# Two middle layer norms of a two-layer vision tower: variances by a constant matrix instead of a column, queries scaled on the way out of PSUM

## The chip, the cores and the metric

The kernel runs on all 8 cores of one Trainium2 chip. Each core takes 2 of the 16 images and works alone; nothing is exchanged. The metric is the device time in microseconds (us) of the slowest core. The profile is one execution, and its page shows the slowest core, core 0.

## What is computed

The reference, cut to what matters here (two layers on 38 tokens an image, 256 channels):

```python
t = layernorm-free token embedding of 36 patches + 2 class rows          # (16, 38, 256)
# layer 0: differential attention with 8 heads, then
h = hb + attn0(norm0(t)) @ Wo0                                            # "hc1" once its mean is taken off
f = norm(h) @ (W + disha folded in).T ;  x = h + f                        # "hc2"; first middle norm
# layer 1: causal attention, 16 heads of 16 channels, keys = the 38 tokens of the image
X = norm(x)                                                               # second middle norm
q, k, v = X @ q_w.T, X @ k_w.T, X @ v_w.T
scores = q @ k.T / sqrt(16), masked causally
h3 = xn1 + softmax(scores) @ v @ o_w.T
# routed feed-forward: 4 experts, 256 -> 1024 -> 256, GELU, then a last norm with gamma and beta
```

`norm(x) = (x - mean) / sqrt(var + eps)` over the 256 channels of a token.

## The kernel before

**Layout.** A core holds T = 76 tokens (2 images x 38). From the first projection on, activations are kept turned: the 256 channels lie on 128 partitions in EC = 2 chunks, the 76 tokens along the free dimension (tiles `hc1T`, `xn1T`, `hc2T`, slices of `wide`, 128 columns wide with zeros behind the 76). Everything is float32; a float32 product stands in the trace as two matmul records. There are no loops over tiles: each engine has one hand-written instruction list, and the lists meet at semaphores (`wait("name")` before an instruction, `.then_inc(ev["name"])` on the one that it waits for). So the order on each engine is the order of the code, and an instruction that waits holds everything behind it on its engine.

**A norm in the middle.** The means are already taken out of the weights, so the tokens come centred. ScalarE squares the two chunks (`sq1`, `sq2`). TensorE multiplies with the squares as the stationary operand and one column of 1/256 (`mean_col`) as the moving one (`variance`, L331): 76 variances, each on the partition of its token. ScalarE takes the root (`std1` L705, `std2` L719), VectorE the reciprocal of one column (`rstd1` L886, `rstd2` L899). But the factors are needed along the free dimension, on all partitions, so TensorE multiplies once more, the column as stationary operand spread over 128 columns and an identity as the moving one (`spread`, L326), into PSUM.

**First norm.** The feed-forward product of layer 0 (`turned_product(halves(bank[2]), wf, hc1T)`, L310) is made of the tokens before the norm. ScalarE copies it from PSUM (`ffn_sb` L707), VectorE multiplies it with the spread factors (`ffn_r` L889), adds the residual chunk by chunk (`hc2T` L891) and makes `xn1T` (L892). TensorE meanwhile writes the causal masks into the score banks (L444) and a mean term (L319).

**Second norm.** TensorE makes queries and keys of `hc2T` before the norm (L310 with `wq1`, `wk1`), with the variance between the halves of the queries. ScalarE makes three copies of each key column (`hc2T_rep` L715), which are the stationary operand of the value product (`values`, L466), and copies the queries (`qT` L721). VectorE sums the rows of `wo1` (L896), takes the reciprocal (L899), takes the mean off `wo1` (`nm_o1` L900, L902), makes `rmask` (spread factors x head mask, 128x304, L907) and masks the keys for 4 heads at a time (`km`, L912, two chunks). `scores(c)` (L475) fills the score banks of chunk c; VectorE takes the maxima (`smx` L920) and subtracts them (`prob` L923); ScalarE applies the exponential with the factor of the query's row as its scale (`prob` L734, `scale=rstd2`). The values get the factor of their key: two selection products (L489) bring it onto the value rows (`vscale` L725), and L730 (ScalarE) and L931, L933 (VectorE) apply it. Then TensorE turns the probabilities (L508) and multiplies them with the values (L522).

**GpSimd** is idle in this stretch: its list goes from the splitting of a bias (L1092 to L1096, over before 23 us) to one product for the values of image 0 (`vb` L1104), which waits for ScalarE's `v1` (L730).

## Time and profile before

| | us |
|---|---|
| median of 3 runs | 62.9 (62.5 to 63.33) |
| the profiled execution's own time | 63.14 |
| its span, first to last instruction on core 0 | 61.3 |
| around the span | 1.84 |
| spans of the 8 cores | 59.9 to 61.3 |
| PE, DVE, ACT, POOL busy | 53.5, 27.3, 22.7, 12.7 |

PE is TensorE's matmuls, PEld its loads of the stationary operand, DVE VectorE, ACT ScalarE, POOL GpSimd. A matmul's end is modelled, so PE's busy time says less than the order of its starts. The stretch of the change lies between 25 and 34 us of the span.

### The profile page before, as it was taken

The numbers are of one execution on the slowest core, as the hardware profiler recorded it, in microseconds if no ns is written. First come the engines' busy times: TensorE is split into PE (matmuls) and PEld (weight loads), VectorE is DVE, ScalarE is ACT, GpSimd is POOL, SyncE is SP. The second block draws the span as 40 slices with busy tenths as digits, with TensorE's granted clock in tenths as the row PEclk, the third lists the DMA queues.
The fourth block names the chain that finished last, engine by engine and source line by source line (L and its number), as shares of the span: only waits on it lengthen the run. The fifth ranks groups of instructions, "written<-read, shape, count | busy, mean of one in ns | idle before, by whom it ended". The sixth has DMA issues, their size and how long they took to land.

```text
span 61.3 us, 1251 instructions; the slowest of 8 cores (59.9 to 61.3 us)
## 1 busy us (share of the span) xinstructions
PE 53.5 (87%) x480; PEld 47.2 (77%) x480; DVE 27.3 (45%) x97; ACT 22.7 (37%) x64; POOL 12.7 (21%) x37
## 2 busy tenths in 40 slices
PE   4999359898999799999999999999999999999400
PEld 3786339588896677879868869999999999999300
DVE  1000004949969624156979753689511511000650
ACT  2600000457479453337919233902610110132900
POOL 6920007639408960000004000300000000000000
PEclk9999999999999999999999999999999999999999
DMA  0799999998999999899951000000000000000001
GB/s 0 219 236 220 257 296 320 312 315 298 245 326 305 396 353 337 300 342 332 348 215 49 0 0 0 0 0 11 0 0 0 0 0 0 0 11 0 0 0 54
DMA packets 2550, 9.34 MB, mean 152 GB/s; under 512 B 452, under 2 KB 880, under 8 KB 1776
## 3 DMA queue, kind: packets, MB, share of 16 engines
q1 hardware_dynamic: 2480, 9.19, 48.1%
q8 instruction: 4, 0.07, 0.4%
q10 hardware_dynamic: 64, 0.06, 0.3%
q14 instruction: 2, 0.02, 0.1%
HBM read 9.17 MB, written 0.08 MB: 151 GB/s over the span
## 4 chain that ended last, share of the span: by engine, by line
PE 64%; DVE 14%; DMA 12%; ACT 2%; issue 2%; SPq 1%; DVEq 0%; ACTq 0%
PE psum L612 20%; DMA embed_sb<-in_embed 12%; PE psum L310 8%; PE psum L579 5%; PE psum L301 4%; PE psum L553 3%; PE psum L466 3%; PE psum L319 3%; PE psum L408 2%; DVE prod L838 2%; DVE psum L840 2%; PE psum L326 2%; PE psum L341 2%; PE psum L363 2%; SPq L267 1%
## 5 line engine op out<-in xcount | busy, mean ns | idle before, releaser
L612 PE MATMUL psum<-wide,w_sb 128*128 128x128 f32 (+1 forms) x112 | 14.6, 270 | 0.0
L612 PEld LDWEIGHTS psum<-wide,w_sb 128*128 128x128 f32 x112 | 14.0, 192 | 0.0
L301 PE MATMUL psum<-still 128*128 128x256 bf16 x50 | 8.2, 311 | 0.9 <-POOL still L1045 0.9
L301 PEld LDWEIGHTS psum<-still 128*128 128x128 bf16 x50 | 5.5, 115 | 2.0 <-POOL still L1045 0.9
L579 PE MATMUL psum<-wo_sb,wide 128*76 128x128 f32 x32 | 5.9, 274 | 0.0
L341 PE MATMUL psum<-embed_sb 128*76 128x128 f32 x24 | 3.2, 278 | 1.9 <-DMA embed_sb<-in_embed 1.9
L804 DVE BATCH_NORM_STATS2 stats<-psum 76x6 f32<-76x128 f32 x2 | 0.5, 295 | 8.8 <-PE psum L341 8.8
L341 PEld LDWEIGHTS psum<-embed_sb 128*76 128x76 f32 x24 | 2.6, 147 | 2.3 <-DMA embed_sb<-in_embed 2.3
L758 ACT ACTIVATE wide<-up_b 128x76 f32<-128x76 f32 x6 | 1.5, 264 | 7.0 <-DVE up_b L988 7.0
L988 DVE TENSOR_TENSOR up_b<-psum,b_tok 128x76 f32<-128x76 f32 x5 | 1.2, 238 | 6.4 <-PE psum L612 6.1
L669 ACT ACTIVATE hc0T<-psum 128x76 f32<-128x76 f32 x2 | 0.4, 233 | 9.0 <-PE psum L354 9.0
L310 PE MATMUL psum<-wide,wl_sb 128*128 128x128 f32 x24 | 3.6, 284 | 0.0
L579 PEld LDWEIGHTS psum<-wo_sb,wide 128*76 128x76 f32 x32 | 3.5, 148 | 0.0
L363 PE MATMUL psum<-wqkv_sb,hc0T 128*76 128x128 f32 (+1 forms) x20 | 3.0, 296 | 0.2 <-ACT hc0T L669 0.2
L310 PEld LDWEIGHTS psum<-wide,wl_sb 128*128 128x128 f32 x24 | 3.1, 191 | 0.1
L1012 DVE BATCH_NORM_STATS2 stats<-psum 76x6 f32<-76x128 f32 x2 | 0.5, 295 | 5.2 <-PE psum L579 5.2
L1104 POOL TENSOR_TENSOR vb<-v,const_sb 114x240 f32<-114x240 f32 x1 | 0.6, 617 | 10.2 <-ACT v L730 10.2
L310 PE MATMUL psum<-wide,w_sb 128*128 128x128 f32 x16 | 2.6, 295 | 0.0
L363 PEld LDWEIGHTS psum<-wqkv_sb,hc0T 128*76 128x76 f32 x20 | 2.2, 147 | 0.5 <-issue 0.3
L380 PEld LDWEIGHTS psum<-prod,const_sb 76*76 76x76 f32 x32 | 2.3, 148 | 0.4 <-DVE prod L832 0.4
L380 PE MATMUL psum<-prod,const_sb 76*76 76x64 f32 x32 | 2.4, 234 | 0.2 <-DVE prod L832 0.2
L1043 POOL TENSOR_TENSOR rstd<-var,expo 76x2 f32<-76x2 f32 (+1 forms) x2 | 1.3, 662 | 5.8 <-DVE var L962 5.3
(198 smaller groups left out, 101.5 us busy)
## 6 DMA issues: line engine op xcount, KB each, us to landing
w_sb<-in_w SPq DMA_DIRECT2D x4, 1024.0 KB, 18.6
wl_sb<-in_wl SPq DMA_DIRECT2D x1, 1024.0 KB, 10.6
wo_sb<-in_wo SPq DMA_DIRECT2D x1, 1024.0 KB, 14.7
embed_sb<-in_embed SPq DMA_DIRECT2D x3, 332.0 KB, 6.0
wqkv_sb<-in_wqkv SPq DMA_DIRECT2D x3, 256.0 KB, 6.1
w_sb<-in_w SPq DMA_DIRECT2D x1, 640.0 KB, 8.3
const_sb<-in_const SPq DMA_DIRECT2D x1, 217.5 KB, 5.7
out<-y SPq DMA_DIRECT2D x1, 80.0 KB, 1.7
```

What stands on the lines that cost most here:

```text
L301: mm(o, still[:, :].to_broadcast([P, P]), still[:, :].to_broadcast([P, WARM]), start=not started, stop=not started, skip_group_check=True)
L310: last = mm(dst[j], w[:, c, j * P:(j + 1) * P], x[:, c, :], start=(c == 0), stop=(c == EC - 1))
L319: last = mm(bank[7][:, 0:TP], neg_row_means[:, c:c + 1].to_broadcast([P, P]), x(c), start=False, stop=(stop and c == EC - 1))
L341: last = mm(h0[j], patches_sb[:, c, :], tok_w_sb[:, c, j * P:(j + 1) * P], start=(c == 0), stop=(c == PC - 1))
L363: last = mm(o, hc0T[:, c, :], wqkv_sb[:, i, c, cols], start=(c == 0), stop=(c == EC - 1))
L380: last = mm(s0[:, 0], ident[0:T, 0:T], prod0[0:T, d].rearrange("p n m -> p (n m)"), start=(k == 0), stop=(k == D0 - 1))
L466: last = mm(value_rows[b], keys, wv1[:, c, :], start=(c == 0), stop=(c == EC - 1))
L553: last = mm(unpicked[:, e, :], w1_sb[:, 0, c * NX + e, :], hc3T[:, c, :], start=(c == 0), stop=(c == EC - 1))
L579: last = mm(y_out[c], hT[:, f, 0:T], wo2_sb[:, f, c * P:(c + 1) * P], start=(f == 1), stop=(f == FC - 1), skip_group_check=True)
L612: last = mm(o[:, 0:n], w1_sb[:, f, c * NX + e, :], xm[:, e, c, 0:n], start=(k == 0), stop=(k == NX * EC - 1), skip_group_check=True)
L758: fn(hT[:, f, 0:T], x, ACT.Gelu).then_inc(ev["ff_ready"], 1)
L1043: return tt(dst, x, exponents, ALU.pow)
```

## The change

`mean_mat`, a 128x128 tile whose every element is 1/256, was in the kernel before, written once and read by nothing. Now it is the stationary operand of both variance products and the squares (128x76) are the moving one, so that each of the 128 partitions gets the variances of all 76 tokens. Root and reciprocal then work on 128x76 instead of 76x1 (or 102x1), and the two `spread` products are gone. Further:

- `ffn_r` reads the feed-forward product straight from PSUM; ScalarE's copy is gone.
- VectorE multiplies the queries by the factor as it takes them from PSUM (ScalarE's copy is gone), behind `rmask` and ahead of `km`; the exponential has no scale.
- The three copies of each key column are made by GpSimd and carry the factor (`xn2T_rep`, two products of 128x228), instead of ScalarE's plain copies. So the selection products, `vscale` and the factors on the values are gone. `values(0)` is cut in two: its first chunk ahead of `scores(0)`, its second behind `scores(1)`.
- Taking the mean off `wo1` moves from VectorE to GpSimd, behind these products.
- GpSimd no longer writes `rstd2`, `sq2` and the selection matrices `keysel` near the start of the program.

```diff
+            def variance_everywhere(dst, sq):
+                for c in range(EC):
+                    last = mm(dst, mean_mat[:, :], sq(c), start=(c == 0), stop=(c == EC - 1))
+                return last
@@ tensor
-            variance(bank[6][0:T, 16:17], sq1, T).then_inc(ev["var1_done"], 1)
+            variance_everywhere(variance1, lambda c: sq1[:, c, :]).then_inc(ev["var1_done"], 1)
             turned_product(halves(bank[2]), wf, hc1T, js=(1,)).then_inc(ev["ffn_done"], 1)
-            wait("rstd1_ready")
-            wait("hb0_ready")
-            spread(bank[3][:, 0:TP], rstd1[0:T, :], ident[0:T, 0:TP]).then_inc(ev["r1b_done"], 1)
...
             wait("sq2_ready")
-            variance(bank[6][0:TH, 20:21], sq2, TH).then_inc(ev["var2_done"], 1)
+            variance_everywhere(variance2, lambda c: sq2[:, c, :]).then_inc(ev["root2_in"], 1)
             turned_product(halves(bank[2]), wq1, hc2T, js=(1,)).then_inc(ev["q1_done"], 1)
-            wait("xn1_ready")
+            wait("hb0_ready")
             turned_product(halves(bank[3]), wk1, hc2T, js=(0,))
-            wait("rstd2_ready")
-            both = ident.rearrange("p (b k) -> p b k", b=GB)[0:TH, :, 0:S]
-            spread(bank[6][:, 32:32 + T], rstd2[0:TH, :], both).then_inc(ev["r2b_done"], 1)
             turned_product(halves(bank[3]), wk1, hc2T, js=(1,)).then_inc(ev["k1_done"], 1)
...
             wait("q1_copied")
-            wait("hc2_repeated")
-            values(0).then_inc(ev["v1_done"], 1)
+            wait("xn2_repeated")
+            values(0, (0,))
             scores(0).then_inc(ev["s1_done"], 1)
             scores(1).then_inc(ev["s1_done"], 1)
-            wait("keysel_ready")
-            for b in range(GB):
-                last = mm(value_scale[:, b:b + 1],
-                          keysel[0:TH, b, :, :].rearrange("p j k -> p (j k)"),
-                          rstd2[0:TH, :], start=True, stop=True)
-            last.then_inc(ev["vscale_done"], 1)
-            wait("rmask_ready")
+            wait("xn2_repeated", EC)
+            values(0, (1,)).then_inc(ev["v1_done"], 1)
+            wait("root2_ready")
             values(1).then_inc(ev["v1_done"], 1)
@@ scalar
-            fn(std1[0:T, :], bank[6][0:T, 16:17], ACT.Sqrt, bias=ln_eps[0:T, 0:1]).then_inc(ev["std1_ready"], 1)
-            wait("ffn_done")
-            fn(ffn_sb[:, :, :], chunks(bank[2]), ACT.Copy).then_inc(ev["ffn_copied"], 1)
+            fn(std1[:, :], variance1, ACT.Sqrt, bias=ln_eps[:, 0:1]).then_inc(ev["std1_ready"], 1)
...
-            for c in range(EC):
-                last = fn(hc2T_rep[:, c, :, :, :], hc2T[:, c, 0:T].rearrange("p (b k) -> p b k", b=GB).unsqueeze(2)
-                          .to_broadcast([P, GB, KT, S]), ACT.Copy)
-            last.then_inc(ev["hc2_repeated"], 1)
-            wait("var2_done")
-            fn(std2[0:TH, :], bank[6][0:TH, 20:21], ACT.Sqrt, bias=ln_eps[0:TH, 0:1]).then_inc(ev["std2_ready"], 1)
-            wait("q1_done")
-            fn(qT[:, :, :], chunks(bank[2]), ACT.Copy).then_inc(ev["q1_copied"], 1)
+            wait("root2_in")
+            fn(root2[:, :], variance2, ACT.Sqrt, bias=ln_eps[:, 0:1]).then_inc(ev["root2_ready"], 1)
             fn(junk[:, 0:1], still[:, 0:1], ACT.Exp)
...
-            fn(v1[:, :], value_rows[0], ACT.Copy, scale=vscale[:, 0:1]).then_inc(ev["v1_copied"], 1)
+            fn(v1[:, :], value_rows[0], ACT.Copy).then_inc(ev["v1_copied"], 1)
...
-                fn(x, x, ACT.Exp, scale=rstd2[:, :]).then_inc(ev["p1_ready"], 1)
+                fn(x, x, ACT.Exp).then_inc(ev["p1_ready"], 1)
@@ vector
-            nc.vector.reciprocal(rstd1[0:T, :], std1[0:T, :]).then_inc(ev["rstd1_ready"], 1)
-            wait("r1b_done")
-            wait("ffn_copied")
-            step(tt(ffn_r[:, :, :], ffn_sb[:, :, :], over_chunks(bank[3][:, 0:T]), ALU.mult))
+            nc.vector.reciprocal(rstd1[:, :], std1[:, :]).then_inc(ev["rstd1_ready"], 1)
+            wait("ffn_done")
+            wait("rstd1_ready")
+            step(tt(ffn_r[:, :, :], chunks(bank[2]), over_chunks(rstd1[:, :]), ALU.mult))
...
             step(red(nm_o1[:, :], wo1, AX, ALU.add))
-            wait("std2_ready")
-            nc.vector.reciprocal(rstd2[0:TH, :], std2[0:TH, :]).then_inc(ev["rstd2_ready"], 1)
-            step(ts(nm_o1[:, :], nm_o1[:, :], -1.0 / E, None, ALU.mult))
-            for c in range(EC):
-                last = ts(wo1[:, c, :], wo1[:, c, :], nm_o1[:, c:c + 1], None, ALU.add)
-            last.then_inc(ev["wo1_ready"], 1)
-            wait("r2b_done")
-            tt(rmask[:, :, :], bank[6][:, 32:32 + T].unsqueeze(1).to_broadcast([P, HR, T]),
+            ts(nm_o1[:, :], nm_o1[:, :], -1.0 / E, None, ALU.mult).then_inc(ev["nm_o1_ready"], 1)
+            wait("root2_ready")
+            nc.vector.reciprocal(inv_root2[:, :], root2[:, :]).then_inc(ev["inv_root2_ready"], 1)
+            wait("inv_root2_ready")
+            tt(rmask[:, :, :], inv_root2[:, :].unsqueeze(1).to_broadcast([P, HR, T]),
                hmask.unsqueeze(2).to_broadcast([P, HR, T]), ALU.mult).then_inc(ev["rmask_ready"], 1)
+            wait("q1_done")
+            tt(qT[:, :, :], chunks(bank[2]), over_chunks(inv_root2[:, :]), ALU.mult).then_inc(ev["q1_copied"], 1)
             wait("rmask_ready")
             wait("k1_done")
@@ gpsimd, between the bias and vb
+            both = inv_root2[:, :].rearrange("p (b k) -> p b k", b=GB).unsqueeze(2).to_broadcast([P, GB, KT, S])
+            wait("inv_root2_ready")
+            for c in range(EC):
+                wait("hc2_ready", c + 1)
+                tt(xn2T_rep[:, c, :, :, :], hc2T[:, c, 0:T].rearrange("p (b k) -> p b k", b=GB).unsqueeze(2)
+                   .to_broadcast([P, GB, KT, S]), both, ALU.mult).then_inc(ev["xn2_repeated"], 1)
+            wait("nm_o1_ready")
+            for c in range(EC):
+                last = nc.gpsimd.tensor_scalar(wo1[:, c, :], wo1[:, c, :], nm_o1[:, c:c + 1], None, ALU.add)
+            last.then_inc(ev["wo1_ready"], 1)
```

## Rows read from the trace of the kernel before

**Rows 1.** The page of core 0: TensorE's granted clock in 40 slices, the chain.

```profile
PEclk9999999999999999999999999999999999999999
...
PE 64%; DVE 14%; DMA 12%; ACT 2%; issue 2%; SPq 1%; DVEq 0%; ACTq 0%
```

**Rows 2.** The chain that ended last, core 0: start, length in us, what.

```profile
26.11 0.49 PE psum L326 x2
...
29.33 0.18 PE psum L326 x2
...
30.86 0.66 PE psum L475 x16
31.52 0.49 PE psum L489 x4
32.01 0.96 PE psum L466 x4
...
33.41 0.23 PE psum L508 x2
```

**Rows 3.** Instructions in order of time, first norm, core 0: start us, length us, instruction.

```profile
25.04 0.41 PE L331 MATMUL psum<-mean_col,sq 128*76 128x1 f32 x4
...
25.54 0.26 ACT L705 ACTIVATE std<-psum,ln_eps 76x1 f32<-76x1 f32 x1 [0.58 <-PE psum L331]
25.90 0.16 DVE L886 RECIPROCAL rstd<-std 76x1 f32<-76x1 f32 x1 [1.24 <-ACT std L705]
...
26.64 0.31 DVE L889 TENSOR_TENSOR ffn_r<-ffn_sb,psum 128x152 f32<-128x152 f32 x1 [0.58 <-PE psum L326]
...
27.32 0.42 ACT L711 ACTIVATE sq<-wide 128x76 f32<-128x76 f32 x2 [0.98 <-DVE wide L891]
...
27.89 0.44 PE L331 MATMUL psum<-mean_col,sq 128*102 128x1 f32 x4
```

**Rows 4.** The same view, second norm and scores.

```profile
28.37 0.26 ACT L719 ACTIVATE std<-psum,ln_eps 102x1 f32<-102x1 f32 x1
...
29.02 0.62 DVE L902 TENSOR_SCALAR wl_sb<-wl_sb,nm_o 128x256 f32<-128x256 f32 x2
...
29.55 0.47 DVE L907 TENSOR_TENSOR rmask<-psum,const_sb 128x304 f32<-128x304 f32 x1
...
30.10 0.86 DVE L912 TENSOR_TENSOR km<-psum,rmask 128x304 f32<-128x304 f32 x2
...
31.33 0.86 DVE L920 TENSOR_REDUCE smx<-psum 128x8 f32<-128x304 f32 x2 [0.37 <-PE psum L475]
...
33.65 0.37 PEld L508 LDWEIGHTS psum<-const_sb,prob 128*114 128x114 f32 x4 [0.18 <-ACT prob L734]
```

**Rows 5.** Groups by form: line, instruction, count, busy us, mean ns of one.

```profile
L948 DVE RECIPROCAL rec<-psum 128x9 f32<-128x9 f32 x2 | 0.4, 220 | 0.1
...
L872 DVE RECIPROCAL inv_ms<-psum 76x8 f32<-76x8 f32 x1 | 0.2, 204 | 0.9 <-PE psum L416 0.9
...
L817 DVE TENSOR_TENSOR lam_p<-const_sb 128x32 f32<-128x32 f32 x1 | 0.2, 175 | 0.0
...
L886 DVE RECIPROCAL rstd<-std 76x1 f32<-76x1 f32 x1 | 0.2, 159 | 1.2 <-ACT std L705 1.2
```

**Rows 6.** Two forms like the new ones: ScalarE's root by form, TensorE's in order of time.

```profile
L697 ACT ACTIVATE rms_wide<-inv_ms 76x128 f32<-76x128 f32 x2 | 0.5, 301 | 0.7 <-DVE inv_ms L872 0.7
...
38.49 1.09 PE L553 MATMUL psum<-hc3T,w_sb 128*128 128x76 f32 x8
```

**Rows 7.** VectorE and GpSimd side by side, in order of time.

```profile
18.57 1.62 DVE L859 TENSOR_TENSOR prodv<-psum,amix 76x512 f32<-76x512 f32 x3
...
20.11 0.33 DVE L863 TENSOR_TENSOR sums_both<-sums 76x8 f32<-76x8 f32 x1
...
18.61 1.80 POOL L1085 TENSOR_TENSOR prodv<-amix,v 76x256 f32<-76x256 f32 x3 [2.63 <-DVE amix L852]
...
11.51 0.73 POOL L1043 TENSOR_TENSOR rstd<-var,expo 76x2 f32<-76x2 f32 x1 [0.47 <-DVE var L811]
```

More of the change, by code:

```diff
@@ L166, in tower_kernel @@
         ln_eps = sb("ln_eps", [P, 2])
-        std1 = sb("std1", [P, 1])
-        rstd1 = sb("rstd1", [P, 1])
-        ffn_sb = sb("ffn_sb", [P, EC, T])
+        std1 = sb("std1", [P, T])
+        rstd1 = sb("rstd1", [P, T])
         ffn_r = sb("ffn_r", [P, EC, T])
-        sq2 = sb("sq2", [P, EC, P])
-        std2 = sb("std2", [P, 1])
-        rstd2 = sb("rstd2", [P, 1])
+        sq2 = sb("sq2", [P, EC, T])
+        root2 = sb("root2", [P, T])
+        inv_root2 = sb("inv_root2", [P, T])
         rmask = sb("rmask", [P, HR, T])
-        hc2T_rep = sb("hc2T_rep", [P, EC, GB, KT, S])
-        keysel = sb("keysel", [P, GB, KT, S])
+        xn2T_rep = sb("xn2T_rep", [P, EC, GB, KT, S])
         qT = sb("qT", [P, EC, T])
@@ L245, in tower_kernel @@
         v0_psum = bank[2][0:T, 0:E]
+        variance1, variance2 = bank[6][:, HALF:HALF + T], bank[6][:, P + HALF:P + HALF + T]
         rms_out = bank[0][:, 0:TP], bank[2][:, 0:TP]
@@ L452, in _, with values @@
             wait("sq2_ready")
-            variance(bank[6][0:TH, 20:21], sq2, TH).then_inc(ev["var2_done"], 1)
+            variance_everywhere(variance2, lambda c: sq2[:, c, :]).then_inc(ev["root2_in"], 1)
             turned_product(halves(bank[2]), wq1, hc2T, js=(1,)).then_inc(ev["q1_done"], 1)
-            wait("xn1_ready")
+            wait("hb0_ready")
             turned_product(halves(bank[3]), wk1, hc2T, js=(0,))
-            wait("rstd2_ready")
-            both = ident.rearrange("p (b k) -> p b k", b=GB)[0:TH, :, 0:S]
-            spread(bank[6][:, 32:32 + T], rstd2[0:TH, :], both).then_inc(ev["r2b_done"], 1)
             turned_product(halves(bank[3]), wk1, hc2T, js=(1,)).then_inc(ev["k1_done"], 1)
-            def values(b):
-                for c in range(EC):
-                    keys = hc2T_rep[:, c, b, :, :].rearrange("p j k -> p (j k)")
+            def values(b, chunks_=range(EC)):
+                for c in chunks_:
+                    keys = xn2T_rep[:, c, b, :, :].rearrange("p j k -> p (j k)")
                     last = mm(value_rows[b], keys, wv1[:, c, :], start=(c == 0), stop=(c == EC - 1))
@@ L499, in _ @@
                 if g == 0:
+                    wait("xn1_ready")
                     add_mean(nm_f, lambda c: xn1T[:, c, :])
@@ L704, in _ @@
             wait("var1_done")
[L705 to L708 removed]
+            fn(std1[:, :], variance1, ACT.Sqrt, bias=ln_eps[:, 0:1]).then_inc(ev["std1_ready"], 1)
             for c in range(EC):
                 wait("hc2_ready", c + 1)
[L711 to L712 removed]
+                last = fn(sq2[:, c, :], hc2T[:, c, 0:T], ACT.Square)
             last.then_inc(ev["sq2_ready"], 1)
[L714 to L721 removed]
+            wait("root2_in")
+            fn(root2[:, :], variance2, ACT.Sqrt, bias=ln_eps[:, 0:1]).then_inc(ev["root2_ready"], 1)
             fn(junk[:, 0:1], still[:, 0:1], ACT.Exp)
[L724 to L727 removed]
             wait("v1_done")
[L730 removed]
+            fn(v1[:, :], value_rows[0], ACT.Copy).then_inc(ev["v1_copied"], 1)
             for c in range(EC):
@@ L927, in _ @@
             wait("v1_done", GB)
-            wait("vscale_ready")
             wait("vb_ones")
             full = KC - 1
-            stt(out=vb[:, 1, 0:full, 0:KT * D1], in0=value_rows[1][:, 0:full * KT * D1].rearrange("p (g w) -> p g w", g=full),
-                scalar=vscale[:, 1:2], in1=vmask.unsqueeze(1).to_broadcast([KR, full, KT * D1]), op0=ALU.mult, op1=ALU.mult)
-            ts(vb[0:S, 1, full, 0:D1], value_rows[1][0:S, full * KT * D1:E], vscale[0:S, 1:2], None,
-               ALU.mult).then_inc(ev["vb1_ready"], 1)
+            tt(vb[:, 1, 0:full, 0:KT * D1], value_rows[1][:, 0:full * KT * D1].rearrange("p (g w) -> p g w", g=full),
+               vmask.unsqueeze(1).to_broadcast([KR, full, KT * D1]), ALU.mult)
+            nc.vector.tensor_copy(vb[0:S, 1, full, 0:D1], value_rows[1][0:S, full * KT * D1:E]).then_inc(ev["vb1_ready"], 1)
             wait("pt_done", 1)
@@ L1062, in _ @@
             last.then_inc(ev["vb_ones"], 1)
-            for b in range(GB):
-                last = nc.gpsimd.tensor_copy(keysel[:, b, :, :], ident[:, b * HALF:b * HALF + S].unsqueeze(1)
-                                             .to_broadcast([P, KT, S]))
-            last.then_inc(ev["keysel_ready"], 1)
             wait("var0_ready")
```

23 lines of the change are left out of this document (5 added, 18 removed).

## The prediction

> **What bounds the kernel now.** I read the page first. TensorE holds 64% of the chain that ended last, and its granted clock is full in every slice [rows 1]. The question is therefore what the change does to the order of TensorE's starts, and to the few places where TensorE waits.
>
> Next I read the chain between 25 and 34 us. From the first `spread` at 26.11 us on it is TensorE without a break: the second `spread` at 29.33, the scores at 30.86, the selection products at 31.52, the values of image 1 at 32.01 and the first transposes at 33.41 [rows 2]. All later stages hang on those transposes, so what the change is worth is the shift of the transposes and of what follows them.
>
> Then I read the timeline for the waits that hide behind this. Going by the first norm [rows 3], from the first variance matmul (25.04) to `ffn_r` (26.64) there is a loop of root, reciprocal and `spread` over four engines, 1.60 us long. The squares of the second norm end at 27.74 and its variance starts at 27.89, so that variance waits for the squares, which wait for `ffn_r`. From there to the first masked keys at 30.10 are 2.21 us [rows 3, 4]. VectorE then has a gap of 0.37 us before the maxima, the only slack on this path [rows 4]. TensorE's load for the second group of transposes waits 0.18 us for the exponential [rows 4].
>
> **What one wide reciprocal costs** is the term that decides. The trace has none on 76 columns. It has three narrow ones: 159 ns on 1 column, 204 ns on 8, 220 ns on 9 [rows 5]. That is 45 ns for 7 more columns (6.4 ns each) and 61 ns for 8 more (7.6 ns each). Other instructions of VectorE need far less per column: 0.31 us on 152 columns and 0.47 us on 304 is 1.05 ns a column [rows 3, 4], and a product of 32 columns takes 175 ns, hardly more than a one-column reciprocal [rows 5]. The reading of PSUM, which the two narrow ones with 8 and 9 columns do, could explain part of the 45 ns, so I keep both ends: 0.16 + 75 x 1.05 ns = 0.24 us at one end, 0.16 + 75 x 7.6 ns = 0.73 us at the other, a little more if the step is that of the pair 8 and 9. I take r = 0.70 us, near the rows of the same instruction, as the other end would make 8 columns cost 166 ns where 204 stand.
>
> The Trainium skill says two things here, both on its page "VectorE: DVE Perf Modes". The section "First, the fixed hardware budget" says that the reciprocal is an iterative divide that is repeated 8 times per element; at the page's 0.96 GHz that is 8.3 ns a column, an estimate of 0.78 us, and the sum below would be about 0.15 us longer. The section "The TRN2 errata" gives VectorE 58 cycles plus one per element from SBUF to SBUF, an estimate of 0.14 us, which leads to the first rival. The trace agrees with the first far better.
>
> **First norm.** Removed: the stretch between the reciprocal's end (26.06) and `ffn_r` (26.64) shrinks from 0.58 us to one hand-over of 0.04, so -0.54. Added: the variance now loads a 128x128 operand and moves 76 columns, the form of L553, whose 8 records take 1.09 us [rows 6]; 4 of them are 0.55 to 0.63, against 0.41 [rows 3], so +0.20. The root on 76 columns lies between 0.26 and 0.30 us (one column, and 128 columns) [rows 3, 6]: +0.05. The reciprocal adds r - 0.16. Together r - 0.45 = **+0.25 us** for `ffn_r`, `hc2T` and the squares. ScalarE's copy of the feed-forward product lay beside the `spread` and frees nothing on the path. TensorE, which has no `spread` to do (0.49 us), has the masks and the mean term done about 0.4 us sooner and then idles for `hc2T`: its saved time is lost here, as the wait for `hc2T` ends last.
>
> **Second norm.** The variance starts 0.25 us late, at about 28.15. From there: variance 0.60, to ScalarE 0.05, root 0.30, to VectorE 0.10, reciprocal 0.70, `rmask` 0.04 + 0.45, `qT` 0.28 (152 columns take 0.31 with the next one following close) and then `km`: 2.52 us against 2.21, **+0.31**. The first masked keys come +0.56 us late, near 30.65. What was ahead of `rmask` on VectorE, the subtraction on `wo1` (0.62 us at 29.02), is gone to GpSimd and is in that difference already: `rmask` at 29.55 started when it ended [rows 4]. The removed second `spread` (0.18 us of TensorE [rows 2]) gives nothing back, since TensorE has its keys finished near 30.2 and then waits for VectorE. Queued behind `qT` on VectorE are both `km`, then maxima and subtractions, so a wait there moves them all.
>
> **GpSimd.** The two key products (228 columns) take about 0.56 us each: three products of 256 columns took 1.80 [rows 7]. They and `rmask` are released by the same reciprocal, near 29.85. Both inputs of `rmask` now lie in SBUF. The trace shows what that means beside a product of GpSimd: VectorE's tiny product with two SBUF inputs (8 columns) took 0.33 us and ended at 20.44, just after GpSimd's third product ended at 20.41, while 32 columns with GpSimd idle take 0.175 [rows 5, 7]; VectorE's three products with one input in PSUM ran beside GpSimd in 1.62 us for 1280 columns, 1.27 ns each [rows 7]. So I take it that one of the two is held for the other. Released together, VectorE was first (18.57 against 18.61 [rows 7]), and here it also has its own reciprocal as releaser, so I hold GpSimd back by `rmask`, 0.45 us: first key product done near 30.95, then half of `values(0)`, 0.49 us (half of 0.96 [rows 2]), then `scores(0)` near 31.5. Without this hold the scores would wait for the masked keys, to about 31.15 (before: 30.86). The second key product, done near 31.5, is not waited for until after the scores. The subtraction on `wo1` follows it, some 1 to 1.3 us on GpSimd (bounds by 0.5 to 1 of the product's rate; the trace has no such form), is needed at 36.5 us only, but stands ahead of `vb` of image 0, which is ready near 33.2: hidden by about half a microsecond. If that cover were gone, each 0.1 us over it would delay the product of probabilities and values by as much.
>
> The Trainium skill, page "SBUF — State Buffer", section "Who interferes with whom", says that a VectorE instruction with two SBUF inputs contends with a GpSimd one that reads SBUF, and the later of the two is blocked for the whole instruction. By it the hold is as above, and without it the sum would be about 0.2 us less.
>
> **From the scores to the end.** The order behind the scores costs TensorE the same as before: -0.49 for the selection products [rows 2], +0.49 for the second half of `values(0)`. The scores are +0.70 us late, so the values of image 1 and the first transposes are too. At the second group of transposes TensorE had waited 0.18 us for the exponential [rows 4]. That wait goes: maxima and subtractions are late by 0.70 too, but ScalarE's three instructions there (`v1` and two exponentials) lose their scale and otherwise stay as they were. So 0.70 - 0.18, about **+0.5 to +0.6 us**, stays and reaches the end. The work that GpSimd sheds near the start gives nothing: the next instruction there, at 11.51 us, came after 0.47 us of waiting for VectorE [rows 7]. The exponential's table load has over 2 us of cover, as before.
>
> The sum: 63.14 (the profiled execution: span 61.3 and 1.84 around it) + 0.6 = 63.7 us. That execution lies 0.24 above the median of the runs, so on the median 62.9 + 0.6 = **63.5 us**.
>
> **Rivals.**
> 1. *The reciprocal is cheap* (r = 0.24). For: everything else on VectorE runs at about 1 ns a column. Against: the 45 and 61 ns above. Then `ffn_r` comes 0.21 us sooner, the key path takes 2.06 instead of 2.21, but TensorE's own order (keys finished near 29.8) holds the rest, and 0.3 us are gained: 62.6 us. Every other reading between 0.24 and 0.70 lies between; the break-even is r near 0.45.
> 2. *GpSimd goes first* and VectorE's `rmask` is held for one or both key products. Place: 29.85 us. Price: 0.56 us for one, 1.1 for both, on the masked keys and so on all of VectorE's queue. The keys are then +1.1 to +1.7 us late, and after the 0.18 given back the kernel is 1.0 to 1.5 us slower: 63.9 to 64.4, over 2% only when both are ahead. It decides as soon as GpSimd starts before VectorE does. For: a hand-over between engines took 0.04 to 0.1 us in all rows, so it is close. Against: VectorE was first where both were released together.
> 3. *No contention at all*: the scores wait for the masked keys alone, +0.56 - 0.18, some 0.4 us slower: 63.3 us.
>
> **How the numbers follow.** The forecast (with its neighbour, the third rival) has 0.65, the cheap reciprocal 0.2, GpSimd first 0.12, something not listed 0.03. The range takes in the first rival and the scatter of a median (the three runs lie within 0.4 us of theirs) at the low end, 62.4, and the dearer half of the second rival at the high end, 64.3. Two per cent, about what a measurement of this kernel can tell from no change, is 1.26 us: faster by more would need over twice of what the cheap reciprocal gives (0.03); slower by more needs both key products ahead of `rmask`, or r well over 0.8 with the hold on top (0.1); within it 0.87.
>
> **What would show it.** Right: two RECIPROCALs of 128x76 near 0.7 us; `ffn_r` about 1.85 us behind the first variance matmul; TensorE idle ahead of the queries' product (about 0.4 us) and ahead of `values(0)` (0.5 to 0.8); `xn2T_rep` starting about when `rmask` ends, and the first half of `values(0)` starting when the first of them is done and a gap of about 0.5 us ahead of the maxima. Wrong: reciprocals near 0.25 us, `rmask` far longer than 0.47 us, key products over 0.8 us each, or a granted clock below full somewhere after the new idle stretches, which would cost TensorE much more than all of this.

## The result, and the profile after

| | before | after |
|---|---|---|
| median of 6 runs each | 62.69 us | 63.58 us |
| ratio after / before | | 1.0126 (95% interval 1.0073 to 1.0178) |
| the same comparison once more, 12 runs of the changed kernel | 62.71 us | 63.43 us, 1.0104 (1.0067 to 1.014) |

The changed kernel is slower by 0.65 to 0.8 us, 1.0 to 1.3%: less than the 2% at which a difference was to be called one, but both intervals leave 1 out. 63.5 us had been forecast. Every ratio in this document compares only executions that are not in the slower state, in which some cores show a lower granted clock and the time is longer; the medians of this table are of all executions.

First the page of the changed kernel: its span, the granted clock, the chain.

```profile
span 63.7 us, 1226 instructions; the slowest of 8 cores (60.3 to 63.7 us)
...
PEclk9999999999997555599999999999999999999999
...
PE 58%; DMA 19%; DVE 8%; ACT 4%; SPq 3%; issue 2%; POOL 1%; DVEq 0%; POOLq 0%; ACTq 0%
```

The page shows the slowest core, core 2, which in this one execution ran at half the granted clock for some 7 us before the stretch of the change; it is not the change, and what follows is read on core 4, whose clock was full throughout. Starts differ between cores by when their first loads land, so all times below are compared from the first variance matmul on: 25.04 us before [rows 3], 24.47 us after.

The first norm, in order of time (start us, length us, instruction, idle time of its engine before it), core 4 after:

```profile
24.47 0.64 PE L328 MATMUL psum<-sq,mean_mat 128*128 128x76 f32 x4
...
25.21 0.32 ACT L698 ACTIVATE std<-psum,ln_eps 128x76 f32<-128x76 f32 x1 [0.82 <-PE psum L328]
...
25.64 0.63 DVE L864 RECIPROCAL rstd<-std 128x76 f32<-128x76 f32 x1 [1.54 <-ACT std L698]
...
26.37 0.32 DVE L867 TENSOR_TENSOR ffn_r<-psum,rstd 128x152 f32<-128x152 f32 x1
...
27.10 0.68 PE L307 MATMUL psum<-wide,wl_sb 128*128 128x128 f32 x4 [0.49 <-DVE wide L869]
...
27.62 0.57 PE L328 MATMUL psum<-sq,mean_mat 128*128 128x76 f32 x4
```

`ffn_r` stands 1.90 us behind the first variance matmul, where it stood 1.60 [rows 3]: +0.30. The reciprocal is 0.63 us where it was 0.16. What the first norm lost is not the reciprocal alone: the variance on all partitions, from its first matmul to the root, takes 0.74 us where it took 0.50. TensorE, which has no spread to do, idles 0.49 us ahead of the queries' product, as long as the spread had taken [rows 2]. The second variance keeps the same 0.30 (3.15 against 2.85 us).

The second norm and the scores, the same view and core:

```profile
28.22 0.32 ACT L704 ACTIVATE root<-psum,ln_eps 128x76 f32<-128x76 f32 x1 [0.81 <-PE psum L328]
...
28.58 0.63 DVE L877 RECIPROCAL inv_root<-root 128x76 f32<-128x76 f32 x1 [0.45 <-ACT root L704]
29.24 0.47 DVE L881 TENSOR_TENSOR rmask<-inv_root,const_sb 128x304 f32<-128x304 f32 x1
29.34 1.53 POOL L1074 TENSOR_TENSOR xn2T_rep<-wide,inv_root 128x228 f32<-128x228 f32 x2 [7.22 <-DVE inv_root L877]
29.64 0.31 DVE L884 TENSOR_TENSOR qT<-psum,inv_root 128x152 f32<-128x152 f32 x1
...
29.86 0.84 DVE L888 TENSOR_TENSOR km<-psum,rmask 128x304 f32<-128x304 f32 x2
...
30.39 0.66 PE L463 MATMUL psum<-wl_sb,xn2T_rep 128*114 128x256 f32 x2 [0.82 <-POOL xn2T_rep L1074]
30.86 1.83 POOL L1078 TENSOR_SCALAR wl_sb<-wl_sb,nm_o 128x256 f32<-128x256 f32 x2
...
30.98 0.72 PE L472 MATMUL psum<-km,qT 64*38 64x152 f32 x16
...
32.36 0.39 ACT L708 ACTIVATE v<-psum 114x256 f32<-114x256 f32 x1 [2.30 <-PE psum L463]
...
32.83 0.62 POOL L1083 TENSOR_TENSOR vb<-v,const_sb 114x240 f32<-114x240 f32 x1
...
33.47 0.38 PE L501 MATMUL psum<-const_sb,prob 128*114 128x128 f32 x2
```

From the second variance to the masked keys (`km`) there are now 2.24 us against 2.21 [rows 3, 4]: nothing lost there. But TensorE stands idle for 0.82 us ahead of the first half of the values, and what ends that wait is GpSimd. The chain of the same core says it in three pieces (start, length, what):

```profile
28.58 0.64 DVE inv_root L877
...
29.34 0.91 POOL xn2T_rep L1074
...
30.39 0.66 PE psum L463 x2
```

Reciprocal, key product on GpSimd, values on TensorE: the masked keys, whose first half starts at 29.86 and takes 0.46 us, are there at 30.32 and are not the last thing that the scores wait for. The scores start 6.51 us behind the first variance matmul (before: 5.75, at 30.79).

### The profile page after: what moved, and what is told of

Read it like the earlier page. It is cut to its first block, busy times and chain, and to the rows that moved or that the text cites. A ratio compares the mean times of both kernels' runs of the same rounds, so it can differ in the third digit from the quotient of the medians.

```text
span 63.7 us, 1226 instructions; the slowest of 8 cores (60.3 to 63.7 us)
## 1 busy us (share of the span) xinstructions
PE 56.3 (88%) x472; PEld 49.9 (78%) x472; DVE 27.8 (44%) x96; ACT 21.3 (33%) x59; POOL 15.3 (24%) x37
## 4 chain that ended last, share of the span: by engine, by line
PE 58%; DMA 19%; DVE 8%; ACT 4%; SPq 3%; issue 2%; POOL 1%; DVEq 0%; POOLq 0%; ACTq 0%
PE psum L605 19%; DMA w_sb<-in_w 13%; PE psum L307 7%; DMA embed_sb<-in_embed 6%; PE psum L572 5%; PE psum L298 5%; PE psum L463 3%; PE psum L546 3%; PE psum L411 3%; PE psum L316 2%; SPq L268 2%; ACT junk L647 2%; PE psum L396 2%; POOL xn2T_rep L1074 1%; PE psum L328 1%
## 5 line engine op out<-in xcount | busy, mean ns | idle before, releaser
L605 PEld LDWEIGHTS psum<-wide,w_sb 128*128 128x128 f32 x112 | 14.0, 192 | 0.0
L298 PE MATMUL psum<-still 128*128 128x256 bf16 x50 | 10.0, 361 | 0.9 <-POOL still L1019 0.9
L298 PEld LDWEIGHTS psum<-still 128*128 128x128 bf16 x50 | 6.2, 130 | 2.6 <-POOL still L1019 0.9
L1074 POOL TENSOR_TENSOR xn2T_rep<-wide,inv_root 128x228 f32<-128x228 f32 x2 | 1.5, 786 | 9.4 <-DVE inv_root L877 9.4
L307 PE MATMUL psum<-wide,w_sb 128*128 128x128 f32 x16 | 3.5, 386 | 0.0
L344 PEld LDWEIGHTS psum<-embed_sb 128*76 128x76 f32 x24 | 3.3, 175 | 0.2 <-issue 0.2
L307 PEld LDWEIGHTS psum<-wide,w_sb 128*128 128x128 f32 x16 | 3.2, 292 | 0.3 <-DVE wide L861 0.2
L463 PE MATMUL psum<-wl_sb,xn2T_rep 128*114 128x256 f32 x8 | 2.2, 399 | 0.8 <-POOL xn2T_rep L1074 0.8
```

The lines of the kernel that those rows point to most:

```text
L298: mm(o, still[:, :].to_broadcast([P, P]), still[:, :].to_broadcast([P, WARM]), start=not started, stop=not started, skip_group_check=True)
L307: last = mm(dst[j], w[:, c, j * P:(j + 1) * P], x[:, c, :], start=(c == 0), stop=(c == EC - 1))
L344: last = mm(h0[j], patches_sb[:, c, :], tok_w_sb[:, c, j * P:(j + 1) * P], start=(c == 0), stop=(c == PC - 1))
L463: last = mm(value_rows[b], keys, wv1[:, c, :], start=(c == 0), stop=(c == EC - 1))
L605: last = mm(o[:, 0:n], w1_sb[:, f, c * NX + e, :], xm[:, e, c, 0:n], start=(k == 0), stop=(k == NX * EC - 1), skip_group_check=True)
L1074: tt(xn2T_rep[:, c, :, :, :], hc2T[:, c, 0:T].rearrange("p (b k) -> p b k", b=GB).unsqueeze(2) .to_broadcast([P, GB, KT, S]), both, ALU.mu ...
```

## The experiments

Eight further kernels were made, and two kernels were run once more (the changed one and the one with key products by image), each beside the kernel before on the same chip: 12 runs of each, 6 of "queries first". Of each the table gives the ratio with its interval, and from its trace the places of three instructions in us behind the first variance matmul. "Residual" is the first `hc3T` addition behind the second attention; 12.25 before. The column before the last is the residual's delay as a share of 62.7 us, so what the trace alone would make the ratio.

| kernel | `ffn_r` | scores | residual | by the trace | measured ratio |
|---|---|---|---|---|---|
| before | 1.60 | 5.75 | 12.25 | 1 | 1 |
| changed | 1.90 | 6.51 | 12.92 | 1.011 | 1.0126 (1.0073 to 1.0178), 1.0104 (1.0067 to 1.014) |
| first norm as before | 1.60 | 6.22 | 12.62 | 1.006 | 1.0065 (1.0032 to 1.0099) |
| second norm as before | 1.89 | 6.05 | 12.55 | 1.005 | 1.0049 (1.0019 to 1.008) |
| half reciprocals | 1.66 | 6.04 | 12.44 | 1.003 | 1.0014 (0.9976 to 1.0052) |
| scores first | 1.89 | 6.00 | 12.87 | 1.010 | 1.0074 (1.0044 to 1.0104) |
| key products by image | 1.90 | 6.27 | 12.68 | 1.007 | 1.0006 (0.9967 to 1.0045), 1.0051 (1.0012 to 1.0091) |
| mean term in the gap | 1.90 | 6.52 | 12.86 | 1.010 | 1.0037 (0.9999 to 1.0074) |
| queries first | 1.90 | 6.45 | 12.97 | 1.011 | 1.0112 (1.0064 to 1.016) |
| hybrid | 1.60 | 5.97 | 12.31 | 1.001 | 1.0013 (0.9974 to 1.0053) |

The three places agree on all 8 cores within 0.03 us, but for core 2 of the changed kernel. The time of a run is that of its slowest core, so it scatters more than they do. Steadier is the mean span of all 8 cores over the same executions, as the difference to the kernel before run beside it: first norm as before +0.40 us, second norm as before +0.30, half reciprocals +0.19, scores first +0.58, key products by image +0.26 and then +0.37, mean term in the gap +0.45, queries first +0.71, hybrid -0.02, the changed kernel again +0.64. The delays of the residual are 0.37, 0.30, 0.19, 0.62, 0.43, 0.61, 0.72, 0.06 and 0.67 in that order (key products by image once), so two means stand clearly below their traces, that of the mean term and the first one by image.

### First norm as before

```diff
-            variance_everywhere(variance1, lambda c: sq1[:, c, :]).then_inc(ev["var1_done"], 1)
+            variance(bank[6][0:T, 16:17], sq1, T).then_inc(ev["var1_done"], 1)
...
+            spread(bank[3][:, 0:TP], rstd1[0:T, :], ident[0:T, 0:TP]).then_inc(ev["r1b_done"], 1)
...
+            fn(ffn_sb[:, :, :], chunks(bank[2]), ACT.Copy).then_inc(ev["ffn_copied"], 1)
...
-            nc.vector.reciprocal(rstd1[:, :], std1[:, :]).then_inc(ev["rstd1_ready"], 1)
+            nc.vector.reciprocal(rstd1[0:T, :], std1[0:T, :]).then_inc(ev["rstd1_ready"], 1)
```

> The changed kernel with its first norm put back as before: column of variances, narrow root and reciprocal, spread over TensorE, ScalarE's copy. Only the second norm is new. Theory A (the wide reciprocals and GpSimd's first key product each cost time on the path): from the first variance matmul to the factors' product 1.60 us instead of 1.90, so 0.30 us less than the changed kernel's +0.79, +0.5 us, ratio 1.008 (1.004 to 1.012). Theory B (all of the loss is made by the second norm, since TensorE's saved spread pays for the first reciprocal): no difference to the changed kernel, ratio 1.0126. Theory C (all of the loss is the first norm's): ratio at or below 1.003.

Measured: 1.0065; `ffn_r` at 1.60, scores and residual 0.29 and 0.30 us sooner than in the changed kernel. Theory A: the new first norm costs 0.30 us. The wider reciprocal (+0.47) and the spread that is saved (-0.48 from the reciprocal's end to `ffn_r`) all but cancel; what the first norm loses on balance is the wider variance (+0.24) and root (+0.06).

### Second norm as before

The edit is shown against the kernel before; those of the other kernels are against the changed one.

```diff
...
-            variance(bank[6][0:T, 16:17], sq1, T).then_inc(ev["var1_done"], 1)
+            variance_everywhere(variance1, lambda c: sq1[:, c, :]).then_inc(ev["var1_done"], 1)
...
-            spread(bank[3][:, 0:TP], rstd1[0:T, :], ident[0:T, 0:TP]).then_inc(ev["r1b_done"], 1)
...
+            step(tt(ffn_r[:, :, :], chunks(bank[2]), over_chunks(rstd1[:, :]), ALU.mult))
```

> The kernel before with only its first norm new; the second norm, GpSimd's list and the queries as before. Theory A: 1.90 us from the first variance matmul to the factors' product, everything behind it +0.30 us, ratio 1.005 (1.002 to 1.008). Theory B: TensorE does without 0.49 us of spread and the loss is made good by the transposes, ratio 1.000 or below. Theory C: ratio 1.0126.

Measured: 1.0049, residual +0.30 us. Theory A again, and the parts add up: +0.30 for the first norm alone and +0.37 for the second alone make the 0.67 of both. In this kernel `ffn_r` is late by 0.29 and the scores by 0.30. The scores, on core 4, come behind TensorE's own work, as they did before [rows 2]: the chain has no gap from the queries' product on.

```profile
24.22 0.64 PE L331 MATMUL psum<-sq,mean_mat 128*128 128x76 f32 x4
...
26.11 0.32 DVE L891 TENSOR_TENSOR ffn_r<-psum,rstd 128x152 f32<-128x152 f32 x1
...
29.58 0.86 DVE L914 TENSOR_TENSOR km<-psum,rmask 128x304 f32<-128x304 f32 x2
...
30.27 0.42 PEld L478 LDWEIGHTS psum<-km,qT 64*38 64x38 f32 x16 [0.34 <-DVE km L914]
```

```profile
28.98 0.49 PE psum L310 x4
29.48 0.86 PE psum L469 x4
30.34 0.66 PE psum L478 x16
```

The load of the first masked keys names VectorE as what ended its 0.34 us, but those keys (0.47 us from 29.58) had been there for 0.2 us, and the changed kernel's load, which came 0.66 us behind its keys, shows the same 0.34 and the same name. That row therefore does not say what the scores wait for; the chain does. So before the change the masked keys had 0.2 to 0.3 us of slack ahead of the scores.

### Half reciprocals

```diff
+            nc.vector.memset(rstd1[:, S:T], 1.0)
+            nc.vector.memset(inv_root2[:, S:T], 1.0)
...
-            nc.vector.reciprocal(rstd1[:, :], std1[:, :]).then_inc(ev["rstd1_ready"], 1)
+            nc.vector.reciprocal(rstd1[:, 0:S], std1[:, 0:S]).then_inc(ev["rstd1_ready"], 1)
...
-            nc.vector.reciprocal(inv_root2[:, :], root2[:, :]).then_inc(ev["inv_root2_ready"], 1)
+            nc.vector.reciprocal(inv_root2[:, 0:S], root2[:, 0:S]).then_inc(ev["inv_root2_ready"], 1)
```

> The changed kernel with both reciprocals on 38 columns instead of 76; the factors of the second image are a constant 1, so the two middle norms of that image are left out. Theory A: if a column costs 6 to 8 ns, each reciprocal takes 0.39 us instead of 0.63, and as both lie on the path and GpSimd's products follow the second, the sum is 0.48 us less than the changed kernel: +0.3 us, ratio 1.005. Rival (the cost of a reciprocal is mostly fixed, or it is off the path): reciprocals of 0.55 us or more, ratio 1.011 or above.

The groups by form (count, busy us, mean ns of one), first of the changed kernel, then of this one, core 4 of each:

```profile
L877 DVE RECIPROCAL inv_root<-root 128x76 f32<-128x76 f32 x1 | 0.6, 629 | 0.5 <-ACT root L704 0.5
L864 DVE RECIPROCAL rstd<-std 128x76 f32<-128x76 f32 x1 | 0.6, 627 | 1.5 <-ACT std L698 1.5
```

```profile
L879 DVE RECIPROCAL inv_root<-root 128x38 f32<-128x38 f32 x1 | 0.4, 392 | 0.5 <-ACT root L704 0.5
L866 DVE RECIPROCAL rstd<-std 128x38 f32<-128x38 f32 x1 | 0.4, 391 | 1.5 <-ACT std L698 1.5
```

627 less 391 ns over 38 columns is 6.2 ns a column; from 1 column (159 ns, [rows 5]) to 38 it is 6.3. So the cost is straight in the columns, and both reciprocals lie on the path: the residual comes 0.48 us sooner than in the changed kernel, twice the 0.24 that one of them saved. Theory A; the ratio, 1.0014, lies below the 1.005 expected, but its interval reaches that. The kernel leaves out the two middle norms of the second image, so its result is not the reference's: it shows a price and is no version to keep.

### Scores first

```diff
-            wait("xn2_repeated")
-            values(0, (0,))
             scores(0).then_inc(ev["s1_done"], 1)
             scores(1).then_inc(ev["s1_done"], 1)
             wait("xn2_repeated", EC)
-            values(0, (1,)).then_inc(ev["v1_done"], 1)
+            values(0).then_inc(ev["v1_done"], 1)
```

> The changed kernel with the first half of the values of image 0 moved behind both score products, so that TensorE no longer waits for GpSimd ahead of the scores. Theory A (GpSimd's first key product, done 0.5 us behind the queries, ends the last wait): scores start when the masked keys are there, about 0.6 us sooner than in the changed kernel; TensorE must still do the moved half (0.49 us) behind them, so of the 0.6 about 0.2 us is kept at the transposes: ratio 1.009 to 1.010. Rival (masked keys are the last wait anyway): scores where they are, ratio 1.0126 or more, as the half that had filled a gap now stands behind the scores (up to +0.49 us, 1.020).

```profile
29.82 0.84 DVE L886 TENSOR_TENSOR km<-psum,rmask 128x304 f32<-128x304 f32 x2
...
30.43 0.76 PE L472 MATMUL psum<-km,qT 64*38 64x152 f32 x16 [0.90 <-DVE km L886]
```

This is core 3 in order of time, first variance at 24.43. With GpSimd out of the way the scores start 0.51 us sooner and wait for the masked keys, the next in line. That settles what ended the wait. But the residual came only 0.05 us sooner, not 0.2: the half of the values that had filled a gap now stands behind the scores, so that TensorE needs 2.95 us from the scores to the first transposes instead of 2.49, and 0.51 less 0.46 is 0.05. The ratio, 1.0074, holds both that and the 0.2.

### Key products by image

```diff
             wait("root2_ready")
+            wait("xn2_repeated", EC * GB)
             values(1).then_inc(ev["v1_done"], 1)
...
-            both = inv_root2[:, :].rearrange("p (b k) -> p b k", b=GB).unsqueeze(2).to_broadcast([P, GB, KT, S])
             wait("inv_root2_ready")
-            for c in range(EC):
-                wait("hc2_ready", c + 1)
-                tt(xn2T_rep[:, c, :, :, :], hc2T[:, c, 0:T].rearrange("p (b k) -> p b k", b=GB).unsqueeze(2)
-                   .to_broadcast([P, GB, KT, S]), both, ALU.mult).then_inc(ev["xn2_repeated"], 1)
+            wait("hc2_ready", EC)
+            for b in range(GB):
+                for c in range(EC):
+                    tt(xn2T_rep[:, c, b, :, :], image(hc2T[:, c, 0:T], b).unsqueeze(1).to_broadcast([P, KT, S]),
+                       image(inv_root2, b).unsqueeze(1).to_broadcast([P, KT, S]), ALU.mult).then_inc(ev["xn2_repeated"], 1)
```

> The changed kernel with GpSimd's two key products of 228 columns cut into four of 114, image 0 first. Theory A (the first key product ends the last wait ahead of the scores): it is done 0.4 us sooner, TensorE starts the half values right behind the queries, scores 0.35 to 0.4 us sooner than in the changed kernel (6.1 to 6.15 us behind the first variance matmul, not 6.51), and that goes to the end: ratio 1.006 to 1.008. Rival (the masked keys or the queries end it): scores where they are, ratio 1.0126.

```profile
29.34 1.83 POOL L1075 TENSOR_TENSOR xn2T_rep<-wide,inv_root 128x114 f32<-128x114 f32 x4 [7.23 <-DVE inv_root L878]
...
30.15 0.66 PE L463 MATMUL psum<-wl_sb,xn2T_rep 128*114 128x256 f32 x2 [0.58 <-POOL xn2T_rep L1075]
...
30.73 0.73 PE L472 MATMUL psum<-km,qT 64*38 64x152 f32 x16
```

(Core 2, first variance at 24.46.) Scores and residual 0.24 us sooner than in the changed kernel, not 0.35 to 0.4: the first small product takes 0.66 us, the others 0.43, so it is held up by 0.23 us just as the large one was. The ratio was 1.0006 at first, below the trace's 1.007, so this kernel and the changed one ran once more on one chip.

> The changed kernel once more, on one chip with the next one, to settle how far the ratio of two of these kernels can be read. From the traces (first variance matmul to the residual of the second attention) it is 0.67 us over the kernel before: ratio 1.0107. If the first measurement stands, 1.0126.

> The changed kernel with GpSimd's key products cut by image, once more. By its trace it keeps 0.43 of the 0.67 us: ratio 1.007, 0.24 us below the changed kernel on the same chip. If its first measurement stands (1.0006), GpSimd's first key product costs more than the trace of the stretch shows and the ratio is below 1.003.

Measured 1.0104 and 1.0051, which is what the two traces say (1.011 and 1.007). The first 1.0006 did not come back, though the two intervals overlap. Nothing in the stretch of the change tells the two runs apart: all three places are the same to 0.01 us. The mean term's kernel below was timed together with the first run, and its ratio too is below its trace; those of queries first and the hybrid, timed with them as well, are not.

### Mean term in the gap

```diff
+            wait("xn1_ready")
+            add_mean(nm_f, lambda c: xn1T[:, c, :])
             wait("q1_copied")
             wait("xn2_repeated")
...
                 if g == 0:
-                    wait("xn1_ready")
-                    add_mean(nm_f, lambda c: xn1T[:, c, :])
                     wait("p1_ready", 1)
```

> The changed kernel with TensorE's mean term (4 records, 0.45 us, from behind the values) moved ahead of the wait for the queries, into the stretch in which TensorE idles. Theory A (between the scores and the transposes TensorE's own order is the last wait): transposes up to 0.45 us sooner, until the first exponential is the last wait, which leaves 0.2 to 0.3 us: ratio 1.008 to 1.009. Rival (the exponential is the last wait already): no difference, 1.0126.

Transposes at 8.84 instead of 9.00, residual 0.06 us sooner; TensorE's idle time ahead of the values fell from 0.82 to 0.38, so the term did go into the gap. But then the exponential is the last wait. On core 3 the chain goes from the scores over the maxima, the subtraction and the exponential to the transposes:

```profile
32.50 0.84 ACT L712 ACTIVATE prob<-prob 128x304 f32<-128x304 f32 x2
...
33.01 0.43 PE L501 MATMUL psum<-const_sb,prob 128*114 128x128 f32 x2
...
33.39 0.65 PE L501 MATMUL psum<-const_sb,prob 128*114 128x128 f32 x4
```

```profile
31.23 0.85 DVE smx L896 x2
32.08 0.39 DVE prob L899
...
32.50 0.47 ACT prob L712
...
33.01 0.43 PE psum L501 x2
```

The second group of transposes starts 9.22 us behind the first variance, in the changed kernel 9.33. Theory A named the right next wait and made too much of the slack ahead of it. The ratio, 1.0037, is better than the trace's 1.010, and its interval leaves that out. The mean over the cores, +0.45 us where the residual has +0.61, is nearer; the kernel was not repeated, and the rest stays open.

### Queries first

```diff
-            tt(rmask[:, :, :], inv_root2[:, :].unsqueeze(1).to_broadcast([P, HR, T]),
-               hmask.unsqueeze(2).to_broadcast([P, HR, T]), ALU.mult).then_inc(ev["rmask_ready"], 1)
             wait("q1_done")
             tt(qT[:, :, :], chunks(bank[2]), over_chunks(inv_root2[:, :]), ALU.mult).then_inc(ev["q1_copied"], 1)
+            tt(rmask[:, :, :], inv_root2[:, :].unsqueeze(1).to_broadcast([P, HR, T]),
+               hmask.unsqueeze(2).to_broadcast([P, HR, T]), ALU.mult).then_inc(ev["rmask_ready"], 1)
```

> The changed kernel with VectorE's scaling of the queries ahead of the head mask's product. The queries read PSUM and one SBUF operand, the mask's product reads two SBUF operands. Contention theory: GpSimd's first key product starts beside the queries, undisturbed, and takes its 0.67 us instead of 0.90, and VectorE's mask product, started beside it, is the one that is held (over 0.6 us instead of 0.47); scores 0.2 us sooner at best, ratio 1.010 to 1.014. Rival (the first key product is long for a reason of its own, and the two engines do not hold each other): 0.90 and 0.47 us again, ratio 1.0126.

GpSimd's first key product alone and VectorE's two instructions, first in this kernel (core 3), then in the changed one (core 4):

```profile
29.04 0.67 POOL L1074 TENSOR_TENSOR xn2T_rep<-wide,inv_root 128x228 f32<-128x228 f32 x1 [7.24 <-DVE inv_root L877]
...
28.94 0.32 DVE L882 TENSOR_TENSOR qT<-psum,inv_root 128x152 f32<-128x152 f32 x1
...
29.17 0.87 DVE L883 TENSOR_TENSOR rmask<-inv_root,const_sb 128x304 f32<-128x304 f32 x1
```

```profile
29.34 0.90 POOL L1074 TENSOR_TENSOR xn2T_rep<-wide,inv_root 128x228 f32<-128x228 f32 x1 [7.22 <-DVE inv_root L877]
```

This is the contention theory: beside the queries (one operand in PSUM) the key product takes 0.67 us, and now the mask's product, which reads two operands from SBUF and starts second, takes 0.87 instead of 0.47. In these two kernels the second one pays. TensorE starts the half values 0.22 us sooner, but the masked keys come 0.53 later (5.92 against 5.39), so nothing is gained: 1.0112.

### The hybrid

First norm as before, key products by image, mean term in the gap: the edits of those three together.

> Three things together: first norm as before (0.30 us), key products by image (0.35 to 0.4 us), mean term in the gap (0.2 to 0.3 us) on the changed second norm. Theory A adds them, less what they share at TensorE: 0.8 to 0.9 us less than the changed kernel's 0.79, ratio 0.997 to 1.000. Rival (they hide one another): 1.003 or above.

```profile
28.91 1.83 POOL L1081 TENSOR_TENSOR xn2T_rep<-wide,inv_root 128x114 f32<-128x114 f32 x4 [6.93 <-DVE inv_root L884]
...
29.69 0.28 PEld L467 LDWEIGHTS psum<-wl_sb,xn2T_rep 128*114 128x114 f32 x2 [0.29 <-DVE qT L891]
...
30.31 0.73 PE L476 MATMUL psum<-km,qT 64*38 64x152 f32 x16
```

(Core 5, first variance at 24.34.) 1.0013 with an interval across 1; residual +0.06 us. The rival had asked for 1.003 or above. The three gains measured singly are 0.30 + 0.24 + 0.06 = 0.60 of the 0.67 us, and 0.61 were had. So they add, and the expectation was too high only by what the last two had been overestimated. With the new first norm taken out and GpSimd's delay cut, the scheme of the change is level with the kernel before and not ahead of it. No version was found that beats both.

## Why the sum held and one step of it did not, point by point

**The wide reciprocal** was taken at 0.70 us and is 0.63. The choice between 0.24 and 0.73 was made by three narrow rows of the same instruction [rows 5], and they were right: 6.4 ns a column between 1 and 8 columns there, 6.2 to 6.3 measured up to 76. The half reciprocals show that both are on the path at full price. By the Trainium skill, page "VectorE: DVE Perf Modes", section "First, the fixed hardware budget", the reciprocal is an iterative divide with a repeat count of 8, from which the prediction estimated 8.3 ns a column and 0.78 us; the trace agrees that a column is dear and shows it a quarter cheaper, so the measurement decides. The first rival, a cheap reciprocal, is out.

**First norm**, forecast +0.25, measured +0.30. Variance to root +0.24 (forecast 0.20), root +0.06 (0.05), reciprocal +0.47 (0.54), and instead of the 0.58 us around the spread there remain 0.10 from the reciprocal to `ffn_r`, not 0.04: -0.48 (-0.54). So the reciprocal used up all that the missing spread gave, and the variance and the root made the loss. The 0.49 us that TensorE was spared stood idle in the same place, as forecast (about 0.4).

**Second norm: this step failed.** The 2.52 us from the variance to the masked keys (+0.31) were measured as 2.24 (+0.03). From variance to root there are 0.60 with the hand-over, root to reciprocal 0.36, the reciprocal with hand-over 0.66, `rmask` to `qT` 0.40, `qT` to `km` 0.22. Except for the reciprocal each term was too large by 0.04 to 0.06: I added durations where the next instruction starts before the last has ended, and counted hand-overs twice. The masked keys were 0.33 late and not 0.56.

**GpSimd and the values** made up for it. That its first key product would be the last wait of the scores was forecast, and "scores first" and "key products by image" show it. The size was made of errors that cancel: held for 0.45 us, measured 0.23 (0.90 against 0.67), and an own time of 0.56, measured 0.67, started 0.13 behind the reciprocal. Together 1.03 us from the reciprocal's end to the key product's, against some 1.05. The form was another one, too: the key product did not start when `rmask` ended, as the prediction's sign had it, but 0.10 us behind `rmask`'s start, and ran long; at 0.90 us it met one of the signs listed for being wrong (key products over 0.8 us each), though the second took 0.67. From its end to the scores the prediction had 0.49 us for the half values; 0.15 us passed before TensorE started them and 0.59 from there to the scores, 0.74 together. So the scores, +0.70 forecast and +0.76 measured, came out near by luck: that missing 0.25 us outweighed the second norm's surplus. The gap ahead of the maxima was 0.81 us, not 0.5. The third rival (no contention) and the second (GpSimd first) are out, but the second was close: GpSimd started 0.10 us behind VectorE on every core. The price of the third was mis-sized besides. It moves the scores by all of the keys' delay, +0.56, though the prediction itself has the scores at 31.15 without the hold, +0.29, since the keys had slack; with its 0.18 back that would be +0.1 us and 63.0 us, not 63.3.

The contention: with VectorE first GpSimd lost 0.23 us, with GpSimd first VectorE lost 0.40, and beside `qT`, with one PSUM operand, neither lost anything (0.32 and 0.67 us). The Trainium skill, page "SBUF — State Buffer", section "Who interferes with whom", says that the order of issue decides who is blocked; the trace agrees, as the order of `qT` and `rmask` changed it. It also has the later one blocked for the whole instruction. Measured, the later one lost 0.14 us less than the time from its own start to the other's end, in both orders: 0.23 of 0.37 us in the changed kernel (29.34 to 29.71), 0.40 of 0.54 with the queries first (29.17 to 29.71). What those 0.14 us are, no run shows.

**The subtraction on `wo1`** was put at 1 to 1.3 us on GpSimd and hidden by half a microsecond. It takes 1.83 (two of 0.92; VectorE took 0.35 each) and the cover was nearly gone: it ends at 32.69, `v1` is ready at 32.75, and `vb` starts 0.14 us behind the subtraction. In the kernel with key products by image it overran `v1` by 0.45 us and cost nothing that the trace shows, where the prediction had each 0.1 us of overrun delay the product with the values by as much: there `vb` was done at 33.70 on core 2, and TensorE started that product at 34.21 only.

**From the scores to the end** 0.18 us were to come back at the second group of transposes. Measured: first transposes +0.79, second group +0.72, residual +0.67. 0.09 to 0.12 us come back, part of it further on than I said. Where the time of the product with the values went (1.08 us against 1.20) stays open.

**The sum**: +0.6 us forecast, +0.67 by the trace, +0.65 to +0.8 by the measured times. The total is nearer than its terms deserve, by the errors that cancel. TensorE's granted clock stayed full on core 4 behind both new idle stretches, so that sign of being wrong did not appear.

What went where: TensorE was relieved of 1.16 us of work (spreads 0.49 and 0.18, selection products 0.49 [rows 2]). The first 0.49 became idle time before the queries' product, the 0.18 idle time before the values, and the last 0.49 was taken up by the half of the values that moved behind the scores. None of it shortened the path, which ran through the wider variances, the reciprocals and GpSimd's first key product.

## What to carry to other kernels

Working on all partitions is free on VectorE only where the instruction's cost per column is small: price a widened instruction by two rows of the same kind with different widths, not by its neighbours. Price every widened step of the loop, the variance product on TensorE too: in the first norm the reciprocal only cancelled the spread, and the variance made most of the loss. Work taken off the busiest engine is worth nothing while that engine waits for the step that got longer; ask at each removal what it will be waiting for next. When a step moves to an idle engine, its order of release against an engine that shares operand access decides who pays, and in which of the two the wait is on the path.

## What was not expected of the hardware

- A subtraction of a column from 128x256 takes 0.92 us on GpSimd and 0.35 on VectorE, while a product of 128x228 with two tensors takes GpSimd 0.67: per column 3.6 against 2.9 ns, the simpler operation being the dearer one.
- On core 2 of the changed kernel's profile TensorE's granted clock went from full to half, 2.4 to 1.2 GHz, near 20 us. In the stretch of 16 to 17 us TensorE was busy for 0.61 us, as it waited 0.46 us for weights from ScalarE; from 17 to 20 us it was busy for 0.94, 1.00 and 1.00. Some seven us at the low level left that core's span at 63.7 us, 2.3 above the next longest. That wait alone does not explain it: core 6 had the same 0.46 us there, was busy for 0.54 us of its stretch, and kept the full clock. The cause stays open. The rows give, for each stretch, its length, the busy time of each engine with its instructions, the granted clock, the DMA share and GB/s, first of core 2, then of core 6:

```profile
16.00:17.00 1.00, 0.61 (x4) 0.38 (x2) 0.23 (x1) 0.99 (x3) 0.24 (x1) 1.00 1.01 315
...
20.00:21.00 1.00, 0.69 (x7) 0.46 (x4) 0.50 (x3) 0.28 (x2) 0.86 (x4) 0.50 0.90 328
```

```profile
16.00:17.00 1.00, 0.54 (x6) 0.41 (x4) 0.27 (x1) 1.00 (x5) 0.00 (x0) 1.00 0.78 225
...
20.00:21.00 1.00, 0.61 (x8) 0.60 (x9) 0.10 (x2) 0.49 (x2) 0.89 (x3) 1.00 0.93 344
```
